# A third of the low halves of tiles 1 to 12 moves from VectorE to GpSimd

### Which function is being tuned?

```python
def step(carry, qkv):
    K_sum, KV = carry
    q_t, k_t, v_t = qkv
    K_sum = K_sum + k_t
    KV = KV + k_t[..., :, None] * v_t[..., None, :]
    num = jnp.einsum('bhd,bhde->bhe', q_t, KV)
    den = jnp.maximum(jnp.einsum('bhd,bhd->bh', q_t, K_sum), EPS)
    return ((K_sum, KV), num / den[..., None])
# beside it, per expert: h = gelu(x @ W1 + b1); y = h @ W2 + b2, weighted by the gates
```

### Which lines change?

For tiles 1 to 12 VectorE subtracts columns 0 to 767 of the low half only. GpSimd subtracts columns 768 to 1151 in the expert step of the tile in front, behind that step's gather, and once the tile in front has been summed. TensorE waits for it ahead of the third bank, and the next writers of the `outer` buffer wait for it too.

```diff
@@ -267,7 +267,7 @@
     down_ps, ye_ready = sem("down_ps"), sem("ye_ready")
     ye_out = [sem(f"ye_out{n}") for n in range(NX)]
     y_filled = sem("y_filled")
-    high_ready, low_ready = sem("high_ready"), sem("low_ready")
+    high_ready, low_ready, low_third = sem("high_ready"), sem("low_ready"), sem("low_third")
     outer_ready, cum_ps, cq_ready, sums_ready, y_ready = (
         sem("outer_ready"), sem("cum_ps"), sem("cq_ready"), sem("sums_ready"), sem("y_ready"))
     rden_ready, yT_ps, yT_ready, o_ps, x_attn = (
@@ -666,6 +666,8 @@
         if b >= 1:
             act.wait_ge(high_ready, b * 2 - 1 + r)
             act.wait_ge(low_ready, b * 2 - 1 + r)
+            if 2 < b * 2 + r <= LOW_SHARED + 2:
+                act.wait_ge(low_third, b * 2 - 2 + r)
         nc.scalar.copy(outer_of(r)[:, DH, :, :], phib[p][:, r, D:2 * D].rearrange("p (h d) -> p h d", d=DH)
                        ).then_inc(den_ready, 1)
 
@@ -676,6 +678,8 @@
         if from_(b, 1):
             v.wait_ge(high_ready, b * 2 - 1 + r)
             v.wait_ge(low_ready, b * 2 - 1 + r)
+            if 2 < b * 2 + r <= LOW_SHARED + 2:
+                v.wait_ge(low_third, b * 2 - 2 + r)
         if r == 0:
             v.wait_ge(phi_ready, b + 1)
         nc.vector.tensor_tensor(outer_of(r)[:, 0:DH, :, :],
@@ -695,9 +699,25 @@
 
         v.wait_ge(high_ready, b * 2 + r + 1)
         n = kept(r, p)
-        nc.vector.tensor_tensor(low[n], outer[r], high[n].bitcast(f32), ALU.subtract).then_inc(low_ready, 1)
+        cols = slice(0, THIRD if 1 <= b * 2 + r <= LOW_SHARED else HED)
+        nc.vector.tensor_tensor(low[n][:, cols], outer[r][:, cols], high[n].bitcast(f32)[:, cols], ALU.subtract
+                                ).then_inc(low_ready, 1)
+
+    def attn_low_third(pool, i):
+
+
+        b, r = i // 2, i % 2
+        n = kept(r, b % 2)
+        pool.wait_ge(high_ready, i + 1)
+        if r == 1 and 1 <= b <= B - 2:
+            pool.wait_ge(phi_ready, b + 2)
+        pool.wait_ge(low_ready, i + 1)
+        pool.wait_ge(cum_ps, i)
+        nc.gpsimd.tensor_tensor(low[n][:, THIRD:HED], outer[r][:, THIRD:HED], high[n].bitcast(f32)[:, THIRD:HED],
+                                ALU.subtract).then_inc(low_third, 1)
 
     NBANK, EB = 3, E9 // 3
+    THIRD, LOW_SHARED = 2 * EB * D, 12
     NEXT = 512 + H
     first_sums = ps_all[:, EB * D:EB * D + DA]
 
@@ -758,6 +778,8 @@
         for n in range(NBANK):
             cols = slice(n * EB * D, (n + 1) * EB * D)
             o = ps_all[:, n * NEXT:n * NEXT + EB * D]
+            if n == NBANK - 1 and 1 <= i <= LOW_SHARED:
+                pe.wait_ge(low_third, i)
             nc.tensor.matmul(o, tri_r[:, :], high[at][:, cols], start=True, stop=False)
             last = nc.tensor.matmul(o, tri_r[:, :], low[at][:, cols], start=False, stop=True)
         last.then_inc(cum_ps, 1)
@@ -1547,6 +1569,8 @@
             for j in range(NS):
                 if j + AHEAD < NS:
                     gather(pool, j + AHEAD)
+                if j in SUMS_AT[0:LOW_SHARED]:
+                    attn_low_third(pool, SUMS_AT.index(j) + 1)
                 for q, at in enumerate(Y_AT):
                     if j == at:
                         gathers_y(pool, q, 1)
```

### What did one profiled run look like?

How to read it: one execution, slowest core, us unless ns; L and a number is a source line. 1 busy time by engine, 2 the same in 40 slices (tenths; PEclk the granted TensorE clock), 3 DMA queues, 4 the chain that set the end, 5 groups by cost and what they waited for, 6 DMA issues and landing times.

```text
span 349.1 us, 9061 instructions
## 1 busy us (share of the span) xinstructions
PE 331.7 (95%) x2457; PEld 294.5 (84%) x2457; DVE 322.8 (92%) x590; ACT 277.5 (79%) x805; POOL 209.7 (60%) x226
## 2 busy tenths in 40 slices
PE   8999968889999999999999899999998899999995
PEld 3888424689999999999999899999997788778875
DVE  5999999989999999999899899999989799998665
ACT  2997956968998798789788878879997788777751
POOL 3799102855352676767776768778777278884110
PEclk9999989999999999999999999999999999999999
DMA  5883595445354655564665654665552002221112
GB/s 165 240 257 89 154 434 198 101 121 143 117 149 133 173 133 150 160 171 142 169 174 132 190 154 149 165 186 151 135 139 75 1 12 58 55 61 32 30 32 60
DMA packets 47120, 47.04 MB, mean 135 GB/s; under 512 B 8528, under 2 KB 35312, under 8 KB 46816
## 3 DMA queue, kind: packets, MB, share of 16 engines
q1 hardware_dynamic: 42032, 37.23, 35.2%
q0 software_dynamic: 4320, 8.86, 10.9%
q10 hardware_dynamic: 720, 0.38, 0.4%
HBM read 32.88 MB, written 13.50 MB: 133 GB/s over the span
## 4 chain that ended last, share of the span: by engine, by line
PE 55%; DVE 28%; issue 7%; POOL 5%; DMA 2%; ACT 1%; ACTq 1%; DVEq 0%
PE banks L575 11%; PE banks L587 11%; DVE late L784 5%; DVE outer L681 5%; PE banks L1084 3%; PE banks L761 3%; PE banks L762 3%; DVE cq L773 3%; DVE low L698 3%; PE banks L1160 2%; PE banks L1113 2%; PE banks L1142 2%; POOL qkv L436 2%; PE banks L1122 2%; PE banks L1094 2%
## 5 line engine op out<-in xcount | busy, mean ns | idle before, releaser
L503 POOL DMA_INDIRECT xg<-xn_rows,slot_tok x71 | 81.0, 1141 | 72.6 <-PE banks L559 37.9
L604 ACT ACTIVATE xT<-banks,b1T 128x128 f32<-128x128 f32 x284 | 82.0, 380 | 10.1 <-PE banks L575 9.7
L520 POOL DMA_INDIRECT qk_exp<-expert_rows,ranki x64 | 71.3, 1114 | 19.1 <-issue 18.8
L575 PE MATMUL banks<-xgT,w 128*128 128x128 f32 x568 | 75.5, 276 | 0.2 <-ACT xgT L596 0.2
L587 PE MATMUL banks<-w_sb,xT 128*128 x568 | 75.3, 275 | 0.1
L587 PEld LDWEIGHTS banks<-w_sb,xT 128*128 128x128 f32 x568 | 69.3, 192 | 0.9 <-issue 0.3
L575 PEld LDWEIGHTS banks<-xgT,w 128*128 128x128 f32 x568 | 69.0, 192 | 0.8 <-issue 0.6
L773 DVE TENSOR_TENSOR cq<-banks,phi 128x1152 f32<-128x1152 f32 x32 | 43.1, 1347 | 3.9 <-PE banks L762 3.9
L692 ACT CAST high<-outer 128x1152 fp32r<-128x1152 f32 x32 | 37.0, 1156 | 12.2 <-DVE outer L681 10.9
L784 DVE TENSOR_REDUCE late<-cq 128x144 f32<-128x1152 f32 (+1 forms) x32 | 45.4, 1420 | 0.1
L698 DVE TENSOR_TENSOR low<-outer,high 128x1152 fp32r<-128x1152 f32 x32 | 43.6, 1363 | 1.4 <-ACT high L692 1.3
(11 more groups left out here) (223 smaller groups left out, 692.6 us busy)
## 6 DMA issues: line engine op xcount, KB each, us to landing
w<-in_L_ffn_W SPq DMA_DIRECT2D x71, 256.0 KB
expert_rows<-ye SPq DMA_DIRECT2D x71, 64.0 KB
expert_rows<-x_sb SPq DMA_DIRECT2D x2, 2048.0 KB, 9.8
x_sb<-in_L_attn_x SPq DMA_DIRECT2D x8, 256.0 KB, 3.9
xn_rows<-xn_all SPq DMA_DIRECT2D x8, 256.0 KB, 3.5
w_sb<-in_L_ffn_W SPq DMA_DIRECT2D x8, 256.0 KB, 4.5
out<-outer SPq DMA_DIRECT2D x7, 256.0 KB, 2.4
xg<-xn_rows,slot_tok POOLq DMA_INDIRECT x71
```

Source lines behind the costliest of these rows:

```text
L503: pool.indirect_dma_start(out=xg[n][:, :], out_offset=None, in_=xn_dram, in_offset=bass.IndirectOffsetOnAxis(ap=slot_tok[:, j:j + 1], axis ...
L520: pool.indirect_dma_start(out=y_moe[:, i, k, :], out_offset=None, in_=y_dram, in_offset=bass.IndirectOffsetOnAxis(ap=ranki[:, 0, k, i:i + ...
L575: last = nc.tensor.matmul(slot_bank(j)[:, c * P:(c + 1) * P], w1[n][:, c * P:(c + 1) * P], xgT[p][:, :], start=True, stop=True)
L604: last = nc.scalar.activation(hidT[p][:, c, :], slot_bank(j)[:, c * P:(c + 1) * P], ACT.Gelu_apprx_tanh, bias=b1T[:, ds(e * NC + c, 1)])
```

### How long did it take before?

| | us |
|---|---|
| median of 3 runs | 351.1 (350.89 to 352.25) |
| the profiled execution, its own time | 350.9 |
| its span in the profile | 349.1 |
| TensorE (PE) busy | 331.7 (95%) |
| VectorE (DVE) busy | 322.8 (92%) |
| ScalarE (ACT) busy | 277.5 (79%) |
| GpSimd (POOL) busy | 209.7 (60%) |

### What happened to the run time?

Change in run time: -0.48%.

The median is 350.15 us (349.22 to 350.88, 10 runs) against 351.33 us before (350.74 to 352.79, 10 runs); the ratio is 0.9952, 95% interval 0.9936 to 0.9967, or 1.7 us less. The runs of either kernel fall into two groups about a microsecond apart (349.22 to 349.86 and 350.44 to 350.88 with the change, 350.74 to 351.46 and 352.16 to 352.79 before), which is why the two medians differ by only 1.2 us while like groups differ by 1.7 us.

A forecast was written before the change was run, and what follows sets the result against it. The prediction took VectorE to bound the stretch between about 80 and 151 us, with TensorE right behind. Six pairs at 0.38 us gave 2.3 us, less 0.2 us for twelve waits; it forecast 349.1 us, range 347.8 to 351.2.

The forecast's parts named there:

- Which engine bounds the stretch: Between about 80 and 151 us VectorE is the limit, by 0.38 us a pair of tiles over TensorE's 11.37 us.
- The size of VectorE's saving: VectorE's subtraction, cut from 1152 to 768 columns, saves 0.42 us a tile, 0.84 us a pair.
- Six pairs at 0.38 us, 2.3 us: In the stretch from 80 to 151 us, each of six pairs passes 0.38 us to the end, 2.3 us in all.
- an account by pairs: Each shared pair of tiles gives its 0.38 us, so either six tiles give half: 0.85 us or 1.15 us.
- The lead lasting until the extra expert step ahead of tile 16: Behind tile 12 VectorE loses 0.38 us a pair again, but its lead over TensorE should last until that step.
- 0.2 us for twelve waits in TensorE's queue: Twelve more waits in TensorE's queue take 0.2 us off the gain.
- GpSimd's share and its backlog: GpSimd's share takes 1.0 us a tile; GpSimd falls behind by about 0.5 us a tile, only for tiles 10 to 12.
- The way to a slower kernel: GpSimd's backlog makes TensorE wait in the third bank of tiles 10 to 12, delaying gathers: 352.8 us; slower had chance 0.08.

### Why was the prediction right in its direction and too high in its size?

The prediction added up 351.1 - 2.3 + 0.2 us, which is 349.0, and forecast 349.1; measured were 350.15 us and a gain of 1.7 us. It gave "faster by over 0.5%" the chance 0.57 and "within 0.5%" 0.35. The measured 0.48% lies just within, and its interval (0.33 to 0.64%) on both sides.

**Which engine bounds the stretch: right from tile 7 on.** The prediction put the limit on VectorE between 80 and 151 us (tiles 2 to 14), 0.38 us a pair of tiles above TensorE's own 11.37 us. With a third of the subtraction moved away, TensorE took 11.26 to 11.37 us for each pair from tile 6 to 14, where it had taken 11.64 to 11.75. Leaving two thirds of the subtraction out of tiles 1 to 31 changed no further step of tiles 2 to 20: TensorE's pace is the floor there. TensorE lost nothing to VectorE before tile 7, though the chain ran through VectorE there too.

**The size of VectorE's saving: right.** 0.42 us a tile was forecast; the subtraction went from 1.36 to 0.95 us.

**Six pairs at 0.38 us, 2.3 us: this step failed.** It counted every pair through which the chain of waits ran on VectorE. But the chain is followed back from the end and does not say from where on one engine's excess reaches the other. In the kernel before VectorE was at its slow pace from the start of the stretch: its masked sums of tiles 2, 4, 6 and 8 stand 11.73 to 11.77 us apart (timeline):

```profile
80.22 0.30 DVE L715 TENSOR_TENSOR w_in<-banks,cst 128x144 f32<-128x144 f32 x1
...
91.95 0.30 DVE L715 TENSOR_TENSOR w_in<-banks,cst 128x144 f32<-128x144 f32 x1
...
103.68 0.30 DVE L715 TENSOR_TENSOR w_in<-banks,cst 128x144 f32<-128x144 f32 x1
...
115.45 0.30 DVE L715 TENSOR_TENSOR w_in<-banks,cst 128x144 f32<-128x144 f32 x1
```

TensorE's pairs took 11.37, 11.47 and 11.64 us in this stretch. When VectorE first falls behind, it still has room: its work for tile i may end later and later until TensorE, at an even tile, stands waiting for the masked sums. How late VectorE was is seen in the start of its multiplication (`cq`) behind the first matmul of the same odd tile. TensorE's loss is what its step to the next even tile took above 4.94 us, the step of the tiles where it never waits:

| odd tile | 1 | 3 | 5 | 7 | 9 | 11 | 13 |
|---|---|---|---|---|---|---|---|
| before: VectorE's lag, us | 1.35 | 1.70 | 1.99 | 2.37 | 2.58 | 2.49 | 2.58 |
| before: TensorE's loss, us | 0.03 | 0.00 | 0.03 | 0.28 | 0.48 | 0.40 | 0.49 |
| with the change: lag, us | 1.34 | 1.33 | 1.35 | 1.33 | 1.33 | 1.33 | 1.84 |

From tile 7 on, lag less loss is 2.09 to 2.10 us each time: that is the room VectorE has, and only what goes beyond it costs TensorE. With tiles 1 to 6 shared alone the same holds: lags of 1.70, 2.17, 2.48 and 2.59 us at tiles 7, 9, 11 and 13, losses of 0.00, 0.07, 0.39 and 0.50. Rows of the kernel before, TensorE's first matmul and VectorE's multiplication of tiles 7 and 9, and ahead of them the multiplication of tile 1, for which VectorE still waited (timeline):

```profile
77.81 1.36 DVE L773 TENSOR_TENSOR cq<-banks,phi 128x1152 f32<-128x1152 f32 x1 [1.18 <-PE banks L762]
...
110.68 0.42 PE L761 MATMUL banks<-high,tri_r 128*128 128x384 f32 x1
...
113.05 1.35 DVE L773 TENSOR_TENSOR cq<-banks,phi 128x1152 f32<-128x1152 f32 x1
...
122.21 0.43 PE L761 MATMUL banks<-high,tri_r 128*128 128x384 f32 x1
...
124.79 1.35 DVE L773 TENSOR_TENSOR cq<-banks,phi 128x1152 f32<-128x1152 f32 x1
```

With the change VectorE waits for TensorE at each odd tile from 1 to 11. The multiplication of tile 3, both rows of tile 9, and the multiplication of tile 13, where it no longer waits:

```profile
90.06 1.36 DVE L795 TENSOR_TENSOR cq<-banks,phi 128x1152 f32<-128x1152 f32 x1 [0.31 <-PE banks L784]
...
122.83 0.42 PE L783 MATMUL banks<-high,tri_r 128*128 128x384 f32 x1
...
124.16 1.36 DVE L795 TENSOR_TENSOR cq<-banks,phi 128x1152 f32<-128x1152 f32 x1 [0.24 <-PE banks L784]
...
147.30 1.35 DVE L795 TENSOR_TENSOR cq<-banks,phi 128x1152 f32<-128x1152 f32 x1
```

So TensorE lost time before the change only in four pairs (6-8, 8-10, 10-12 and 12-14) and in one single tile (15-16): 0.28 + 0.48 + 0.38 + 0.49 + 0.19 = 1.82 us, and this is the main cause of the measured 1.7 us. The 1.2 us by which the lag grew up to tile 9 (2.58 - 1.35) never reached TensorE. The halves bear it out: with the change in tiles 1 to 6 alone the kernel gained 0.67 us (ratio 0.9981, 0.9965 to 0.9997), with tiles 7 to 12 alone 1.54 us (0.9956, 0.9939 to 0.9973), where an account by pairs gives both the same. The intervals overlap; the traces are clearer, with 0.58 and 1.48 us gained from tile 0 to tile 16, nothing in the pairs 2-4 and 4-6 that the first half had shared, and 0.41 us in the pair 8-10 that it had not.

**The lead lasting until the extra expert step ahead of tile 16: right, but by little.** VectorE does the whole subtraction again from tile 13 on; it was 1.33 us behind at tile 11, 1.84 at tile 13 and 2.21 at tile 15. Before the change a lag of 2.46 us at tile 15 had cost 0.19 us, so about 2.27 us of room are there ahead of tile 16, and the lag stayed just short of it. The extra expert step sets it back to 1.39 at tile 17.

**0.2 us for twelve waits in TensorE's queue: this term failed too.** The steps to the even tiles with the wait are 4.94 to 4.97 us, as in tiles that nothing was changed in.

**GpSimd's share and its backlog: harmless as forecast, by other numbers.** The share of 384 columns took 1.00 to 1.02 us in tiles 1 to 9, as the forecast 1.0, and 1.18 to 1.38 us in tiles 10 to 12. With longer gathers behind it, GpSimd works 15.6 us more in all, 1.3 us a share. Forecast was a backlog that grows by 0.5 us a tile from tile 10 (the prediction's own 1.3 us over 3.5 tiles gives 0.4). The shares ended 3.1 to 3.3 us ahead of their third bank in tiles 2 to 9 and 1.04 to 1.11 us ahead in tiles 10, 11 and 12: the lead fell once, by 2 us, and did not fall on. The last one ended at 138.87 us, and the third bank of tile 12 began at 139.92 (timeline of the kernel with the change):

```profile
137.49 1.38 POOL L716 TENSOR_TENSOR low<-outer,high 128x384 fp32r<-128x384 f32 x1
...
139.92 0.33 PE L783 MATMUL banks<-high,tri_r 128*128 128x384 f32 x1
```

The way to a slower kernel, a backlog that makes TensorE wait, did not come about here, but it wasn't far: with tiles 7 to 12 shared alone a weight load of TensorE waited 0.28 us for GpSimd at tile 12, and 0.24 us of it were lost.

**What was not foreseen: tile 1.** There GpSimd's share starts late, behind a gather of 1.63 us, and stands in the way of VectorE's outer product, which took 1.74 us in place of 1.22. In the kernel before it ran free, and the matmul that waits for the masked sums came 4.53 us behind tile 0's first (69.35 us); with the change it came 4.68 us behind (70.10 us). The rows before:

```profile
72.34 1.22 DVE L681 TENSOR_TENSOR outer<-phi,qkv 128x1024 f32<-128x1024 f32 x1
...
73.48 0.30 DVE L715 TENSOR_TENSOR w_in<-banks,cst 128x144 f32<-128x144 f32 x1
...
73.88 0.48 PE L733 MATMUL banks<-w_in 128*128 128x144 f32 x2 [1.35 <-ACT xT L604]
```

VectorE's subtraction of tile 1 had taken 0.4 us less, and this was given back and 0.15 us more: the kernel with the same cut on VectorE and no work on GpSimd came 0.53 us sooner to tile 1. That kernel gained 2.28 us from tile 0 to tile 31. That this is near the forecast 2.3 is luck: 0.4 us of it lie in tile 1 and 1.84 us behind tile 6, none in the pairs 2-4 and 4-6.

### What carries over to other kernels?

Where two engines work at nearly the same pace, an engine on the chain of waits hasn't cost its whole excess: look at how far it lags behind the other, tile by tile, and count only from where the other one begins to lose time (here tile 8, once the lag had passed 2.1 us). Relief is then worth most shortly before and in the stretch where the room is used up: six tiles took about 2.5 us of work from VectorE either way, and TensorE got 0.58 us of it from the early six and 1.48 us from the late six. When work is given to GpSimd, place it beside VectorE instructions that it doesn't collide with: here beside the multiplication, not beside the outer product.

### What did the runs show of the hardware?

GpSimd's share and VectorE's operations got in each other's way by kind. Beside VectorE's multiplication, which reads one operand from the matmul banks, GpSimd's share took 1.00 to 1.02 us and the multiplication its 1.35 us. Beside the outer product, both of whose operands lie in the state buffer (SBUF), the later one waited for most of the earlier: the outer product that began 0.37 us into a share took 1.74 us in place of 1.22 and ended 1.10 us behind the share's end. Shares that began 0.32, 0.32 and 0.53 us ahead of the end of an outer product took 1.18, 1.18 and 1.38 us, and each ended 0.86 us behind that end. The Trainium skill says in "SBUF — State Buffer", section "Who interferes with whom", that a VectorE instruction with two inputs in the state buffer contends with a GpSimd instruction that reads it, that the order of issue decides which of them is held up, and that an instruction of VectorE with at most one such input, outside the modes that use both ports, doesn't contend. The trace agrees in all twelve shares: nine ran beside the multiplication at 1.00 to 1.02 us, three met an outer product that had begun first.

GpSimd's gathers were held up too, in both kernels: between tiles 1 and 14, one that began 0.07 to 1.09 us into an outer product ended 0.82 to 0.84 us behind its end (1.93 to 1.98 us in all where it began 0.07 to 0.11 us into it). One beside the multiplication alone took 0.94 to 0.95 us, and so did one that began 0.05 to 0.06 us ahead of an outer product. Since each share stands beside the multiplication, it put the next gather onto the outer product, in the first nine tiles (1.78 to 1.98 us). Some gathers of the kernel before met it as well, so over the whole run the two kinds of gather grew by 3.5 us only (from 152.3 to 155.8 us). They cost TensorE nothing that shows: from tile 2 to tile 28 its steps are those of the kernel without work on GpSimd, within 0.03 us.
